# Softmax with the maximum subtracted on VectorE, one exponential per unit and sums on VectorE; the mask added in the position phase

## The diff under test

In every attention phase VectorE subtracts the heads' maxima from the scores into an SBUF tile; ScalarE takes one exponential over the whole unit from there; VectorE sums the exponentials of each head before it inverts the sums. The two PSUM banks of the scores are released after the subtraction (in att0 and att2 as before, after the addition of the position scores). Before, the banks were released after the exponentials in phases without position scores. The mask of layer 0 is added in pos0, by GpSimd, to the constants that VectorE adds to each row of position scores; GpSimd's work per unit in att0 falls from three operations to two besides the multiplication.

```diff
     def exponential(t, i):
-        act.wait_ge(maxed.sem, maxed.at(t, i + 1))
+        act.wait_ge(lowered.sem, lowered.at(t, i + 1))
         act.wait_ge(probs.sem, probs.at(t, i + 1 - NB))
-        for c in range(G):
-            hs = slice(c * keys, (c + 1) * keys)
-            ins = nc.scalar.activation(ex[:, i % NB, hs], psS[i % 2][:, hs] if pos is None else sc[:, i % NB, hs],
-                                       ACT.Exp, bias=mx[:, i % NB, c:c + 1], scale=scale,
-                                       accum_out=sm[:, i % NB, c:c + 1])
-        ins.then_inc(exped.sem, 1)
+        nc.scalar.activation(ex[:, i % NB, :], sc[:, i % NB, :], ACT.Exp, scale=scale).then_inc(exped.sem, 1)
...
     def soft(t, i):
...
         v.reduce_max(mx[:, s, :], src, AX_X).then_inc(found.sem, 1)
         dve.wait_ge(found.sem, found.at(t, i + 1))
-        v.tensor_scalar(mx[:, s, :], mx[:, s, :], -scale, None, ALU.mult).then_inc(maxed.sem, 1)
+        v.tensor_tensor(sv, src, over(mx[:, s, :], 2, keys), ALU.subtract).then_inc(lowered.sem, 1)

     def sums(t, i):
...
+        v.reduce_sum(sm[:, s, :], ex[:, s, :].rearrange("p (h k) -> p h k", h=G), AX_X).then_inc(totalled.sem, 1)
+        dve.wait_ge(totalled.sem, totalled.at(t, i + 1))
         v.reciprocal(rc[:, s, :], sm[:, s, :]).then_inc(summed.sem, 1)
...
-    left = added if pos is not None else exped
+    left = added if pos is not None else lowered
...
     def add_segments(t, i):
...
-        nc.gpsimd.tensor_tensor(seg_t[:], seg_t[:], over(neg_m[:], 1, G), ALU.add).then_inc(seg_inner.sem, 1)
...
 # position phase, layer 0 only
+    def mask(t, s):
+        nc.gpsimd.tensor_tensor(cst_m[0:R2, s % 2, :, :], cst[0:R2, :, bass.ds(first_at - 2 * s - t * 2 * AT_ONCE, WIN)],
+                                over(neg_m[0:R2, bass.ds(t * AT_ONCE + s, 1), :].rearrange("p o j -> p (o j)"), 1, H),
+                                ALU.add).then_inc(masked.sem, 1)
...
+                    if neg:
+                        dve.wait_ge(masked.sem, masked.at(t, s + 1))
                     for c, (a, b) in enumerate(SPLIT):
                         ins = v.tensor_tensor(
                             stage[0:R2, s, a:b, :], ps[s % 2][c][0:R2, 0:(b - a) * WIN].rearrange("p (n j) -> p n j", n=b - a),
-                            cst[0:R2, a:b, bass.ds(first_at - 2 * s - t * 2 * AT_ONCE, WIN)], ALU.add)
+                            cst_m[0:R2, s % 2, a:b, :] if neg else cst[0:R2, a:b, bass.ds(first_at - 2 * s - t * 2 * AT_ONCE, WIN)],
+                            ALU.add)
                     ins.then_inc(staged.sem, 1)
```

More of the change, by code:

```diff
@@ L182, in attention_phase @@
         seg_m = sb("seg_m", [P, S2])
-        neg_m = sb("neg_m", [P, S2])
     x_raw = sb("x_raw", [P, QUAD, P])
@@ L214, in attention_phase @@
         seg_t = sb("seg_t", [P, G, S2])
-    sc = sb("sc", [P, NB, GK]) if pos is not None else None
+    sc = sb("sc", [P, NB, GK])
     ex = sb("ex", [P, NB, GK])
@@ L262, in attention_phase @@
     seg_out = ph.counter("segment_coefficients", 1)
-    seg_inner = ph.counter("segment_steps", 2 * UN)
+    seg_inner = ph.counter("segment_steps", UN)
     seg_used = ph.counter("segments_added", UN)
@@ L277, in attention_phase @@
     found = ph.counter("maxima_found", UN)
-    maxed = ph.counter("maxima", UN)
+    lowered = ph.counter("scores_lowered", UN)
     exped = ph.counter("exponentials", UN)
-    left = added if pos is not None else exped
+    left = added if pos is not None else lowered
+    totalled = ph.counter("sums", UN)
     summed = ph.counter("sums_inverted", UN)
@@ L308, in attention_phase @@
     if segments:
-        loads += [(seg_w, w["seg_w"]), (seg_c, w["seg_c"]), (seg_m8, w["seg_m"]), (neg_m, w["neg_m"])]
+        loads += [(seg_w, w["seg_w"]), (seg_c, w["seg_c"]), (seg_m8, w["seg_m"])]
     CONSTS = 3
@@ L314, in attention_phase @@
     UNITS = UN + LAG + 2
+    S_LAG = 1
     with nc.Block() as block:
@@ L390, in _ @@
             if segments:
-                pool.wait_ge(m_done, 2)
+                pool.wait_ge(m_done, 1)
             def power(t, k, of, to, after=steps, made=powers):
@@ L425, in add_segments @@
                                         ).then_inc(seg_inner.sem, 1)
-                pool.wait_ge(seg_inner.sem, seg_inner.at(t, 2 * i + 1))
-                nc.gpsimd.tensor_tensor(seg_t[:], seg_t[:], over(neg_m[:], 1, G), ALU.add).then_inc(seg_inner.sem, 1)
-                pool.wait_ge(seg_inner.sem, seg_inner.at(t, 2 * i + 2))
+                pool.wait_ge(seg_inner.sem, seg_inner.at(t, i + 1))
                 nc.gpsimd.tensor_tensor(pv, pv, seg_t[:], ALU.add).then_inc(seg_used.sem, 1)
@@ L820, in _ @@
                 v.tensor_copy(seg_m[:], seg_m8[:]).then_inc(m_done, 1)
-                v.tensor_scalar(neg_m[:], neg_m[:], -NEG / scale, None, ALU.mult).then_inc(m_done, 1)
             def mean_off(step, src, st, xc):
@@ L878, in ahead @@
                     soft(t, i)
-                    if i >= 1:
-                        sums(t, i - 1)
+                    if i >= S_LAG:
+                        sums(t, i - S_LAG)
             def project(t):
@@ L910, in soft @@
                 dve.wait_ge(exped.sem, exped.at(t, i + 1 - NB))
+                sv = sc[:, s, :].rearrange("p (h k) -> p h k", h=G)
                 if pos is not None:
@@ L915, in soft @@
                         dve.wait_ge(pos_in[b % 2].sem, pos_in[b % 2].at(t, 16 * (b // 2 + 1)))
-                    sv = sc[:, s, :].rearrange("p (h k) -> p h k", h=G)
                     v.tensor_tensor(sv, src, p_sb[:, b % 2, G * g * WIN:G * (g + 1) * WIN].rearrange(
@@ L988, in turn @@
             def turn(t, first=False, last=False):
-                for i in range(heads_first - 1 if big else 0):
+                for i in range(heads_first - S_LAG if big else 0):
                     sums(t, i)
-                for i in range(heads_first, UN + 1):
+                for i in range(heads_first, UN + S_LAG):
                     if i < UN:
                         soft(t, i)
-                    sums(t, i - 1)
+                    sums(t, i - S_LAG)
                     if i == heads_first and not first:
@@ L1026, in attention_phase, with position_phase @@
     ph.close()
-def position_phase(nc, name, batches, x_in, pos_out, w, *, big, first_at, seg_out=None):
+def position_phase(nc, name, batches, x_in, pos_out, w, *, big, first_at, seg_out=None, neg=None):
     R2 = 2 * batches
@@ L1062, in position_phase @@
     stage = sb("stage", [P, AT_ONCE, H, WIN])
+    if neg:
+        neg_m = sb("neg_m", [P, pairs, WIN])
+        cst_m = sb("cst_m", [P, 2, H, WIN])
     ps = [[ph.psum(f"ps{s}{c}") for c in range(3)] for s in range(2)]
@@ L1071, in position_phase @@
     seg_done, seg_copied, seg_stored = ph.sem("segments_done"), ph.sem("segments_copied"), ph.sem("segments_stored")
-    apart_v, apart_p = ph.sem("apart_vector"), ph.sem("apart_tensor")
+    apart_v, apart_p, apart_c = ph.sem("apart_vector"), ph.sem("apart_tensor"), ph.sem("apart_constants")
     x_loaded = [ph.counter(f"x_loaded{s}", 32) for s in range(AT_ONCE)]
@@ L1077, in position_phase @@
     staged = ph.counter("rows_staged", AT_ONCE)
+    neg_in, neg_made = ph.sem("mask_loaded"), ph.sem("mask_scaled")
+    masked = ph.counter("constants_masked", AT_ONCE)
     stored = [ph.counter(f"rows_stored{s}", 32) for s in range(AT_ONCE)]
@@ L1090, in _ @@
             nc.gpsimd.memset(ones[:], 1.0).then_inc(made, 1)
+            if neg:
+                pool.wait_ge(neg_in, 32)
+                nc.gpsimd.tensor_scalar(neg_m[0:R2], neg_m[0:R2], neg, 0.0, ALU.mult, ALU.add).then_inc(neg_made, 1)
+                pool.wait_ge(neg_made, 1)
+                pool.wait_ge(cst_copied, H)
+                def mask(t, s):
+                    nc.gpsimd.tensor_tensor(cst_m[0:R2, s % 2, :, :], cst[0:R2, :, bass.ds(first_at - 2 * s - t * 2 * AT_ONCE, WIN)],
+                                            over(neg_m[0:R2, bass.ds(t * AT_ONCE + s, 1), :].rearrange("p o j -> p (o j)"), 1, H),
+                                            ALU.add).then_inc(masked.sem, 1)
+                for s in range(AT_ONCE):
+                    if s >= 2:
+                        pool.wait_ge(staged.sem, staged.at(0, s - 1))
+                    mask(0, s)
+                with pool.Fori(1, turns) as t:
+                    for s in range(AT_ONCE):
+                        pool.wait_ge(staged.sem, staged.at(t, 0) + s - 1)
+                        pool.sem_inc(apart_c, 1)
+                        mask(t, s)
         @block.sync
@@ L1095, in _ @@
                 sp.dma_start(t, src).then_inc(w_in, 16)
+            if neg:
+                for i in range(2):
+                    sp.dma_start(neg_m[batches * i:batches * (i + 1)].rearrange("p a j -> p (a j)"),
+                                 w["mask"][i:i + 1, :].broadcast_to([batches, pairs * WIN])).then_inc(neg_in, 16)
             if seg_out:
@@ L1541, in build @@
```

(8 more changed lines are left out.)

## The computation

```python
# layer 0 (att0): heads of 64; position scores bd, segment scores ef, mask
ac = einsum('bqnd,bcnd->bnqc', q + content_bias, k)
bd = rel_shift(einsum('bqnd,brnd->bnqr', q + position_bias, r))
ef = where(segment_matrix, ef[..., 1:], ef[..., :1])
scores = (ac + bd + ef) / sqrt(64) - 1e30 * content_mask
probs = softmax(scores); attn_out = (probs @ v) @ Wo     # then norm, feed-forward, norm
# layer 1 (att1): rms norm, heads of 64, softmax(q k), residual
# layer 2 (att2): heads of 8, softmax((content + pos_shift) / sqrt(8)), norm, gelu feed-forward, norm
# layer 3: self-attention over 128 keys (att3), attention over the context (att4), both with heads of 8
#          and softmax(q k / sqrt(8)); then a mixture of 8 experts, top 2
```

## Where the time went without the edit

| engine | busy us | share of span | instructions |
|---|---|---|---|
| TensorE, matmuls (PE) | 5222.6 | 86% | 33010 |
| ScalarE (ACT) | 3757.2 | 62% | 14586 |
| TensorE, weight loads (PEld) | 3505.6 | 58% | 33010 |
| VectorE (DVE) | 3023.5 | 50% | 7605 |
| GpSimd (POOL) | 2387.5 | 40% | 2617 |

### Profiler output for the unedited kernel

How to read it: one execution, slowest core, us unless ns; L and a number is a source line. 1 busy time by engine, 2 the same in 40 slices (tenths; PEclk the granted TensorE clock), 3 DMA queues, 4 the chain that set the end, 5 groups by cost and what they waited for, 6 DMA issues and landing times. The chain is left out here.

```text
span 6042.5 us, 121907 instructions
## 1 busy us (share of the span) xinstructions
PE 5222.6 (86%) x33010; PEld 3505.6 (58%) x33010; DVE 3023.5 (50%) x7605; ACT 3757.2 (62%) x14586; POOL 2387.5 (40%) x2617
## 2 busy tenths in 40 slices
PE   8788888887899999877787776888878887999999
PEld 4465666665566666445555553444445555777777
DVE  5455555554333333555565564656556555333333
ACT  1366666665687787236666665888867886444444
POOL 0366666665222222023443443777755554000000
PEclk9999999998999999997777777999989998999999
DMA  5511111110100000561111110000000001000000
GB/s 178 178 46 47 43 47 47 45 44 28 30 19 17 14 19 14 171 187 51 54 58 51 54 55 15 19 17 19 16 27 22 25 22 50 7 10 9 9 10 7
DMA packets 245875, 269.07 MB, mean 45 GB/s; under 512 B 46336, under 2 KB 210368, under 8 KB 245440
## 3 DMA queue, kind: packets, MB, share of 16 engines
q1 hardware_dynamic: 225216, 258.78, 14.1%
q10 hardware_dynamic: 20480, 8.40, 0.5%
HBM read 160.15 MB, written 106.97 MB: 44 GB/s over the span
## 5 line engine op out<-in xcount | busy, mean ns | idle before, releaser
L448 POOL TENSOR_TENSOR att_pr<-att_ex,att_rc 128x308 f32<-128x308 f32 (+1 forms) x1280 | 1077.7, 842 | 1859.5 <-DVE att_rc L929 1847.5
L711 PE MATMUL att_psS<-att_k_bd,att_qT 128*128 128x154 f32 (+2 forms) x3584 | 1064.4, 406 | 215.1 <-ACT att_ex L549 146.2
L549 ACT ACTIVATE att_ex<-att_psS,att_mx 128x77 f32<-128x77 f32 (+1 forms) x3072 | 1013.3, 365 | 296.6 <-DVE att_mx L923 295.6
L549 ACT ACTIVATE att_ex<-att_sc,att_mx 128x77 f32<-128x77 f32 x2048 | 709.3, 351 | 419.2 <-DVE att_mx L923 417.3
L722 PE MATMUL att_psT<-att_ident,att_pr 128*77 128x128 f32 (+1 forms) x5120 | 823.6, 286 | 149.6 <-POOL att_pr L448 149.4
L722 PEld LDWEIGHTS att_psT<-att_ident,att_pr 128*77 128x77 f32 (+1 forms) x5120 | 673.0, 155 | 450.6 <-POOL att_pr L448 192.6
L557 ACT ACTIVATE att_pT<-att_psT 77x512 f32<-77x512 f32 (+1 forms) x1280 | 775.6, 606 | 202.6 <-PE att_psT L722 198.7
L711 PEld LDWEIGHTS att_psS<-att_k_bd,att_qT 128*128 128x128 f32 x3584 | 571.8, 203 | 382.1 <-ACT att_ex L549 178.8
L753 PE MATMUL att_psA<-att_wo,att_oT 128*128 128x128 f32 x3584 | 770.7, 322 | 0.0
L921 DVE TENSOR_REDUCE att_mx<-att_psS 128x4 f32<-128x308 f32 (+1 forms) x768 | 421.3, 549 | 619.3 <-PE att_psS L711 556.6
L549 ACT ACTIVATION_READ_ACCUMULATOR att_ex<-att_psS,att_mx 128x1 f32 x3072 | 709.8, 232 | 0.0
(11 more groups left out here) (178 smaller groups left out, 7359.4 us busy)
## 6 DMA issues: line engine op xcount, KB each, us to landing
shifted_scores<-pos_stage SPq DMA_DIRECT2D x256, 312.0 KB, 4.1
att_p_sb<-shifted_scores SPq DMA_DIRECT2D x128, 623.5 KB, 3.9
att_x_raw<-x SPq DMA_DIRECT2D x64, 256.0 KB, 2.9
att_x_res<-x SPq DMA_DIRECT2D x64, 256.0 KB, 2.8
x<-att_h SPq DMA_DIRECT2D x48, 256.0 KB, 2.7
x<-att_x_new SPq DMA_DIRECT2D x32, 256.0 KB, 2.4
att_kvT<-in_ctxT SPq DMA_DIRECT2D x48, 154.0 KB
pos_xi<-in_x ACTq DMA_DIRECT2D x128, 32.0 KB, 3.7
```

The source lines that it names most:

```text
L448: nc.gpsimd.tensor_tensor(pr[:, i % NB, :].rearrange("p (h k) -> p h k", h=G), ex[:, i % NB, :].rearrange("p (h k) -> p h k", h=G), over(r ...
L549: ins = nc.scalar.activation(ex[:, i % NB, hs], psS[i % 2][:, hs] if pos is None else sc[:, i % NB, hs], ACT.Exp, bias=mx[:, i % NB, c:c + ...
L711: mm = pe.matmul(psS[i % 2][:, j * W:(j + 1) * W], qT[:, m, b * P:(b + 1) * P], k_bd[:, m, b, :] if big else k_bd[:, b % 2, G * g:G * (g + ...
```

## Measured

The edit cost 2.8% of the run time.

The changed kernel took 6217.96 us (median; 6214.43 to 6224.66) against 6049.68 us: a ratio of 1.0281, 95% interval 1.0266 to 1.0295. It is 2.8% slower, outside the range and on the other side of the forecast. Its profiled execution spanned 6213.4 us, 171 us more than that of before.

A forecast was written before the change was run, and what follows sets the result against it. The prediction took the attention phases to be bound where PE, ACT and the small chain meet, not by VectorE; phase terms -100, -10, -120, +60, 0 and position phase +5 gave -165 us, so 5885 us, range 5750 to 6010.

The forecast's parts named there:

- ScalarE's relief: Attention phases: four exponentials with accumulator reads, 2.6 us per unit with 128 keys, go; one instruction of about 0.65 us returns.
- VectorE's additions counted as free below saturation: Third attention phase: VectorE rises from 32 to about 44 of 60 us, stays below the end; the phase changes by -120 us.
- The phase with 128 keys: Fourth attention phase: VectorE rises from 424 us by 256 or more to about 690 us busy, becomes the bound: +60 us.
- The mask: Position phase: the mask's addition on GpSimd runs beside a transfer holding the DMA engines at 88%: +5 us.
- The way to slower: VectorE's waits bind fourth and fifth phases (+130, +60), first and third gain only 40: 6200 us; chance of slower 0.14.

## Afterwards

### Why the prediction was wrong

The main cause: VectorE's two new instructions per unit (four heads of one batch), the subtraction and the sum, delay TensorE in the attention phases although VectorE is not full there. They cost 519 us, more than the 349 us that ScalarE's shorter exponentials and the moved mask give. By profiled spans, from kernel to kernel:

| kernel | span us | step us | VectorE busy us |
|---|---|---|---|
| before | 6042.5 | | 3023.5 |
| mask moved alone | 5990.3 | -52 | 3013.4 |
| and one exponential per unit on ScalarE, no sums, one maximum per row as bias | 5693.9 | -296 | 2906.4 |
| and the sums on VectorE | 5967.0 | +273 | 3555.6 |
| the changed kernel: subtraction instead of the scaled bias | 6213.4 | +246 | 4017.3 |

By attention phase, in order, the forecast was -100, -10, -120, +60 and 0 us; measured were +26, +14, +10, +90 and +26. Point by point:

- **ScalarE's relief: mechanism right, and larger than forecast.** The prediction expected about 230 us from the softmax and the mask together in the first three phases, and nothing in the last two. With the mask moved, one exponential per unit and nothing added on VectorE, the kernel took 5694.68 us; by the spans that is worth 349 us (some 50 of it perhaps VectorE's own lighter scaling, an estimate), of which 68 in the phase with 128 keys (725.2 to 656.7 us) and 65 in the phase after it (680.9 to 616.3). The forecast had set VectorE's load against these two phases and no gain beside it; but in the kernel before TensorE waited there for ScalarE's exponentials to release the score banks, 62.3 us in the one and 70.8 us in the other.
- **VectorE's additions counted as free below saturation: the step that failed.** The prediction let VectorE rise "from 32 to about 44 of 60" in the third attention phase and took nothing off, as that "stays below the end". VectorE did rise to 45.8 of 60 us, and the sum and the subtraction cost 52 and 59 us in that phase (from 950.9 us without them to 1002.9 and 1062.2), more than the 104 us that the relief had brought there. Over the run the sum added 649 us of busy time and 273 us of span, a share of 42%; the subtraction 462 and 246, a share of 53%. VectorE, busy 51% to 65% of the span, handed on about half of each added microsecond.
- **How that looks in the trace.** VectorE takes its instructions in order, and in the norm steps and at the start of a turn its instructions follow each other with hardly a gap (0.25 us at most in the norm step looked at) while TensorE waits: 1.70 and 1.96 us for probabilities at the start of a turn of the first attention phase and at its norm step (until 1052 and 1060 us of the changed kernel). Over the whole run TensorE's wait for the probabilities rose from 149 to 330 us. Only where TensorE itself is full, at 57 of 60 us, did the additions cost little: in the second attention phase the sum cost 19 us for 121 us of work, the subtraction 10 for 76. Why about half is handed on elsewhere is not shown. That the two score banks and the few units between maximum and transpose leave no room to even out VectorE's bursts is argued from the kernel's order; a deeper queue was not tried.
- **The phase with 128 keys: right sign, a third of its size missed.** The forecast was +60 us, from 424 us of busy time plus 256 or more against a span of 690; that span was read too short, as the phase took 725.2 us before. Busy time became 677 us as forecast, but the phase took 814.7 us, so VectorE was idle for 138 of them: where its own chain runs without gaps (2.21 us per unit) a wait for the next scores adds to the span, and the chain begins nearly every turn with 3.5 us of such a wait. In this phase the sum cost 67 us for 160 us of work; with the engine nearer to full, the subtraction cost 91 for 121.
- **The mask: right, as far as it was priced apart.** GpSimd's addition in the position phase cost 5.7 us, the forecast 5, and with the mask moved and nothing else changed, the first attention phase took 58 us less.
- **The way to slower was named, with 6200 us, and held too unlikely.** It put 190 us on the fourth and fifth phases and 40 us of gain on the first and third; measured were 115 us and a loss of 36. That its total came within 20 us of the time is luck: the two errors cancel.
- **Sooner probabilities alone do not help.** Turning VectorE's order, so that a unit's sum comes before the next unit's maximum, cut TensorE's wait for the probabilities to 82 us and still made the kernel slower, 6392.88 us in one run, since VectorE then waited 504 us for exponentials. A longer distance between maximum and sum was not tried, so a part of the cost may still lie in the order.

TensorE's granted clock has a part in the price. TensorE's busy time for the same matmuls rose by 111 of the 171 us, and the mean granted clock fell from 0.927 to 0.917. Taken as a mix of the two levels, full and half (2.4 and 1.2 GHz), these means put some 882 and 1031 us of the two spans at the lower level; with one exponential per unit and nothing added it was 672 us (0.941), with the sums as well 895 (0.925). The place of the two waits above shows a wait and a fall of the clock one after the other, in the changed kernel (columns as in the rows of before):

```profile
1050.00:1060.00 10.00, 5.87 (x49) 4.72 (x48) 9.11 (x21) 3.46 (x8) 4.42 (x6) 1.00 0.33 106
1060.00:1070.00 10.00, 9.25 (x47) 7.72 (x48) 9.06 (x18) 2.58 (x7) 7.42 (x9) 0.55 0.00 0
1070.00:1080.00 10.00, 10.00 (x71) 7.19 (x69) 7.83 (x20) 7.03 (x14) 9.63 (x12) 0.94 0.20 64
```

TensorE was busy 5.87 of 10 us at full clock; in the next 10 us the granted clock was 0.55, and four matmuls of the output projection took 1.22 us there, against 0.71 us after the clock had risen again. So a wait for VectorE can cost more than its own length. At most, if all work at the lower level took twice as long, the 149 us more at that level would be some 75 of the 171 us; this is an estimate, and no run separates the clock from the waits. It is not the whole: in the phase with 128 keys TensorE's busy time rose by 48 us while the granted clock went only from 0.96 to 0.95.

### What to carry to other kernels

Moving work from one engine to another is two changes; price each by itself, and do not take the receiving engine's added work as free because its average busy share stays below one. Look at the receiving engine's instructions in order of time: where they stand back to back in parts of a turn and the next engine in the chain is only a few units behind, about half of the added time can show (here 42% and 53%). A run that keeps the relief and leaves out the additions tells at once whether a gain is there to be kept (here 5.8%, the moved mask included).

### What the runs showed of the hardware

An exponential over a whole unit is far cheaper on ScalarE than four with accumulation: with 128 keys 630 ns against 4 x (410 + 249) = 2636 ns. Most of that was the cost of the instruction and of reading the accumulator, not of columns: in the changed kernel one exponential took a mean of 459 ns at 308 columns and 630 at 512, which puts about 0.84 ns on a column and 200 on the instruction. With a bias per row, from PSUM and without accumulation, it took 514 and 690 ns. The Trainium skill, "ScalarE: Activation LUTs", section "What ACT_TABLE_LOAD costs", gives 186 ns plus 0.833 ns per column for an instruction without pointer operands and about 93 ns for each pointer operand; by that page an estimate for 512 columns is 613 ns without the bias pointer and 706 with it. The traces agree nearly, with 630 and 690 ns.

VectorE's subtraction took 478 ns where its scores came from PSUM, as in the last attention phase:

```profile
L915 DVE TENSOR_TENSOR att_sc<-att_psS,att_mx 128x308 f32<-128x308 f32 x256 | 122.5, 478 | 8.8
```

and a mean of 593 ns at the same width where both operands lay in SBUF and GpSimd worked beside it, in the first, while the maximum next to it kept to 474 ns:

```profile
L915 DVE TENSOR_TENSOR att_sc<-att_sc,att_mx 128x308 f32<-128x308 f32 x256 | 151.9, 593 | 8.8
...
L913 DVE TENSOR_REDUCE att_mx<-att_sc 128x4 f32<-128x308 f32 x256 | 121.3, 474 | 8.8
```

One subtraction that began at 1001.26 us, while an addition of GpSimd had been under way since 1001.11, took 0.97 us; the next, which began before GpSimd's addition, took 0.48.

The Trainium skill, "SBUF — State Buffer", section "Who interferes with whom", says that a two-input instruction of VectorE with both inputs in SBUF contends with GpSimd's reads and that a reduction never does. These rows agree: of VectorE's new work, the subtraction in the two phases with position scores is the part that GpSimd can stretch, by about 0.115 us per unit (593 ns in both against 478). GpSimd lost little by it: its busy time in the first attention phase was 642 us, against 623 us with the mask moved alone.
